# A vision block on one core: images 2 to 8 normalised beside the scan instead of ahead of it

## The diff under test

`normalise` now takes image 1 alone (8 slices). The slices of images 2 to 8 are made inside `scan`, one beside each of the first 56 passes, by a new task `norm` that works in token-major form: eight products centre 4 blocks of 128 tokens (the gate is folded into the centring matrix, on ScalarE), ScalarE copies the centred tokens out at once, squares them with a running sum, makes the inverse root, and scales them; four products turn them back and ScalarE applies the affine part. VectorE and GpSimd have no part in it. The convolution's products, three at a time in steps 14, 16 and 18, are spread over steps 13 to 18, and the first z product moves from step 20 to 21. Waits for the shared bank `prep_ps` follow the new order. The four passes-loops of `run` differ in whether they gate, slice and norm. The core of the diff:

```diff
+def over_first(eng, *stages):
+    most = max(lead for lead, _ in stages)
+    for s in range(-most, NS):
+        for lead, what in stages:
+            if 0 <= s + lead < NS:
+                what(0, s + lead)
...
-                over_slices(dve, (5, add), (1, scale), (0, shift))
+                over_first(dve, (5, add), (1, scale), (0, shift))
...
-        CONV_AT = ((14, 14, 14), (16, 16, 16), (18, 18, 18))
+        CONV_AT = ((13, 14, 14), (15, 16, 16), (17, 18, 18))
...
-        SLICE_AT, Z_AT = 15, (20, 22)
+        SLICE_AT, Z_AT = 15, (21, 22)
...
+        NORM_IN_AT, NORM_GATE_AT, CENTRE_AT, TOKENS_AT, SQUARE_AT, SCALE_AT = 2, 8, 9, 10, 11, 12
+        TURN_AT, NORM_OUT_AT, NORM_STORE_AT = 20, 21, 22
+        NORM_PASSES = 2 * (ITERS - CHUNKS)
...
             with eng.Fori(0, CHUNKS - 1) as it:
-                iteration(it, (False, False), (False, False))
-            iteration(CHUNKS - 1, (False, True), (False, False))
-            with eng.Fori(CHUNKS, ITERS) as it:
-                iteration(it, (True, True), (True, True))
+                iteration(it, (False, False), (False, False), True)
+            iteration(CHUNKS - 1, (False, True), (False, False), True)
+            with eng.Fori(CHUNKS, ITERS - CHUNKS) as it:
+                iteration(it, (True, True), (True, True), True)
+            with eng.Fori(ITERS - CHUNKS, ITERS) as it:
+                iteration(it, (True, True), (True, True), False)
...
# SyncE, conv(): the load of the normed tokens
+                        wait(sp, norm_stored, stored, not isinstance(pn, int) or pn > 1)
...
# SyncE, norm()
+                    if m == NORM_IN_AT:
+                        image, at = norm_slice(it, dr)
+                        free, = ready(p + 1)
+                        sp.wait_ge(centred, free)
+                        sp.dma_start(gate_now[:, :], gate_all[:, bass.ds(image, 1)]).then_inc(norm_in, 16)
+                        sp.dma_start(nh[:, :], d["act_scr"][image, :, bass.ds(at, SL)]).then_inc(norm_in, 16)
+                        sp.dma_start(nx[:, :], d["x_tok"][image, :, bass.ds(at, SL)]).then_inc(norm_in, 16)
+                    if m == NORM_STORE_AT:
+                        image, at = norm_slice(it, dr)
+                        made, = ready(p + 1)
+                        sp.wait_ge(norm_out, made)
+                        sp.dma_start(d["xn_scr"][image, :, bass.ds(at + HALO, SL)], nout[:, :]).then_inc(norm_stored, 16)
...
# TensorE, conv()
-                            if g == 0 and slicing:
+                            if g == 0 and beside[0]:
                                 pe.wait_ge(res_ready, pn - 1 - OUT_LAG)
+                            elif g == 0 and beside[1]:
+                                pe.wait_ge(tokens_out, pn - 1)
...
# TensorE, gate(): before the first z product
-                        pe.wait_ge(prep_out, NPREP * (k + OUT_LAG + 1) + 3)
+                        if norming:
+                            pe.wait_ge(norm_out, k + OUT_LAG)
+                        else:
+                            pe.wait_ge(prep_out, NPREP * (k + OUT_LAG + 1) + 3)
...
# TensorE, slice_out(): before the second sum of y
+                            elif norming:
+
+                                pe.wait_ge(tokens_out, k + OUT_LAG + 1)
...
# TensorE, norm()
+                    if m == CENTRE_AT:
+                        pe.wait_ge(norm_in, 48 * (p + 1))
+                        pe.wait_ge(centrer_gated, p + 1)
+
+                        pe.wait_ge(prep_out, NPREP * (p + 2))
+                        for j in range(NBLK):
+                            to, tok = prep_ps[:, j * C:(j + 1) * C], slice(j * P, (j + 1) * P)
+                            nc.tensor.matmul(to, nh[:, tok], gated_centrer[:, :], start=True, stop=False)
+                            mm = nc.tensor.matmul(to, nx[:, tok], w["centrer"][:, :], start=False, stop=True)
+                        mm.then_inc(centred, 1)
+                    if m == TURN_AT:
+                        pe.wait_ge(tokens_scaled, p + 1)
+
+                        pe.wait_ge(prep_out, NPREP * (p + 2) + 3)
+                        for j in range(NBLK):
+                            mm = nc.tensor.matmul(prep_ps[0:C, j * P:(j + 1) * P], ntok[:, j, :], w["ident"][:, :], start=True, stop=True)
+                        mm.then_inc(turned_back, 1)
...
# ScalarE, norm()
+                    if m == NORM_GATE_AT:
+                        act.wait_ge(norm_in, 48 * (p + 1))
+                        act.wait_ge(centred, p + 1)
+                        nc.scalar.activation(gated_centrer[:, :], w["centrer"][:, :], ACT.Copy, scale=gate_now[:, 0:1]).then_inc(centrer_gated, 1)
+                    if m == TOKENS_AT:
+                        act.wait_ge(turned_back, p + 1)
+                        act.wait_ge(centred, p + 2)
+                        nc.scalar.copy(ntok[:, :, :], prep_ps[:, 0:NBLK * C].rearrange("p (j c) -> p j c", j=NBLK)).then_inc(tokens_out, 1)
+                    if m == SQUARE_AT:
+                        act.wait_ge(tokens_out, p + 1)
+                        for j in range(NBLK):
+
+                            mm = nc.scalar.activation(squares[:, j, :], ntok[:, j, :], ACT.Square, accum_out=nstat[:, 0, j:j + 1])
+                        mm.then_inc(norm_step, 1)
+                    if m == SCALE_AT:
+                        act.wait_ge(norm_step, 3 * p + 1)
+                        nc.scalar.activation(nstat[:, 1, :], nstat[:, 0, :], ACT.Ln, bias=neps[:, 0:1], scale=1.0 / C).then_inc(norm_step, 1)
+                        act.wait_ge(norm_step, 3 * p + 2)
+                        nc.scalar.activation(nstat[:, 2, :], nstat[:, 1, :], ACT.Exp, scale=-0.5).then_inc(norm_step, 1)
+                        act.wait_ge(norm_step, 3 * p + 3)
+                        for j in range(NBLK):
+                            mm = nc.scalar.activation(ntok[:, j, :], ntok[:, j, :], ACT.Copy, scale=nstat[:, 2, j:j + 1])
+                        mm.then_inc(tokens_scaled, 1)
+                    if m == NORM_OUT_AT:
+                        act.wait_ge(turned_back, p + 2)
+                        act.wait_ge(norm_stored, 16 * (p + 1))
+                        nc.scalar.activation(nout[:, :], prep_ps[0:C, :], ACT.Identity, bias=w["lng"][:, 1:2], scale=w["lng"][:, 0:1]).then_inc(norm_out, 1)
...
```

More of the change, by code:

```diff
@@ L602, in _, with normalise @@
                 nc.scalar.mul(w["a"][:, :], w["a"][:, :], -1.0)
-def normalise(nc, d, gate):
+def normalise(nc, d, gate, w):
     RING = 8
@@ L617, in normalise @@
         one = sb("one", [C, C])
-        centrer = sb("centrer", [C, C])
-        lng = sb("lng", [C, 2])
+        centrer, lng = w["centrer"], w["lng"]
         eps = sb("ln_eps", [C, 1])
@@ L662, in load @@
                     sp.dma_start(x_in[:, r, :], d["x_tok"][b, :, s * SL:(s + 1) * SL]).then_inc(loaded[r], 16)
-                over_slices(sp, (0, load))
+                over_first(sp, (0, load))
                 sp.wait_ge(ln_set, 1)
@@ L669, in _ @@
                 for r in range(RING):
-                    sp.wait_ge(stored[r], 16 * (B * NS // RING))
+                    sp.wait_ge(stored[r], 16 * (NS // RING))
             @block.vector
@@ L717, in variance @@
                     nc.tensor.matmul(pv[s % NX][0:C, :], averager[:, :], sq[:, s % RING, :], start=True, stop=True).then_inc(var_ready, 1)
-                over_slices(pe, (3, centre), (1, variance))
+                over_first(pe, (3, centre), (1, variance))
             @block.scalar
@@ L743, in store, with scan @@
                     act.dma_start(xn[b, :, HALO + s * SL:HALO + (s + 1) * SL], xo[:, s % RING, :]).then_inc(stored[s % RING], 16)
-                over_slices(act, (4, square), (2, invert), (0, store))
-def scan(nc, d, w):
+                over_first(act, (4, square), (2, invert), (0, store))
+def scan(nc, d, w, gate_all):
     with ExitStack() as ctx:
@@ L768, in scan @@
         NDA, NSLOT, NHR, NHC = 4, 3, 4, 6
+        NBLK = SL // P
         dt_rep = pair("dt_rep", lambda n: sb(n, [P, 2, T]))
@@ L799, in scan @@
         res = sb("res", [C, SL])
+        nh = sb("nh", [C, SL])
+        nx = sb("nx", [C, SL])
+        gated_centrer = sb("gated_centrer", [C, C])
+        gate_now = sb("gate_now", [C, 1])
+        nstat = sb("nstat", [P, 3, NBLK])
+        neps = sb("neps", [P, 1])
+        ntok = sb("ntok", [P, NBLK, C])
+        squares = sb("squares", [P, NBLK, C])
+        nout = sb("nout", [C, SL])
         u_ps = [ctx.enter_context(nc.psum_tensor(f"u_ps{i}", [P, 2 * SL], F32)) for i in range(NSLOT)]
@@ L845, in scan @@
         out_stored = sem("out_stored")
+        norm_in = sem("norm_in")
+        centrer_gated = sem("centrer_gated")
+        centred = sem("centred_first")
+        tokens_out = sem("tokens_out")
+        norm_step = sem("norm_step")
+        tokens_scaled = sem("tokens_scaled")
+        turned_back = sem("turned_back_first")
+        norm_out = sem("norm_out")
+        norm_stored = sem("norm_stored_first")
         CARRY_AT = 10
```

(55 more changed lines are left out.)

2 lines of the change are left out of this document (1 added, 1 removed).

## What the kernel has to compute

```python
def _L0_conv_ref(x, ...):                     # x: (8, 96, 64, 64)
    residual = x
    h = _bn(x, bn1_gamma, bn1_beta, bn1_mean, bn1_var)
    h = conv_general_dilated(h, plk_filter, ..., feature_group_count=C)    # 17 x 17, depthwise
    h = jnp.einsum('bchw,dc->bdhw', h, pw_weight)
    h = gelu(_bn(h, bn2_gamma, bn2_beta, bn2_mean, bn2_var))
    p = h.mean(axis=(2, 3))
    a = sigmoid(relu(p @ se_w1.T + se_b1) @ se_w2.T + se_b2)
    return residual + gamma * h * a[:, :, None, None]

def _L1_conv_ref(x, ...):
    xh = jnp.transpose(x, (0, 2, 3, 1))
    mu, var = xh.mean(-1, keepdims=True), xh.var(-1, keepdims=True)
    xn = (xh - mu) * jax.lax.rsqrt(var + 1e-05) * ln_g + ln_b
    x_seq = xn.reshape(B, H * W, C)           # 4096 tokens of 96 channels
    out = _mamba(x_seq) + flip(_mamba(flip(x_seq, 1)), 1)
    return jnp.transpose(out, (0, 2, 1)).reshape(B, C, H, W)

def _mamba(x_seq, ...):                       # D_INNER 192, D_STATE 16, DT_RANK 6
    x, z = split(x_seq @ W_in)
    x = silu(causal_conv(x, conv_w, conv_b))  # 4 taps
    proj = x @ W_xproj
    dt = softplus(proj[..., :6] @ W_dt + b_dt)
    # h = exp(dt * A) * h + dt * B * x;  y = h . C + x * D, token by token
    y = selective_scan(x, dt, Bm, Cm, A, D)
    return y * silu(z) @ W_out
```

## Where the time went without the edit

| | |
|---|---|
| median of 3 runs | 5626.34 us |
| the profiled execution | 5622.07 us, span 5620.2 us |
| VectorE (DVE) busy | 5265.8 us, 94% of the span |
| GpSimd (POOL) busy | 4899.0 us, 87% |
| TensorE (PE) busy, weight loads (PEld) | 4417.3 us, 79%; 1176.0 us, 21% |
| ScalarE (ACT) busy | 3184.7 us, 57% |
| mean granted TensorE clock | 0.753 |

### Profiler output for the unedited kernel

The page is one execution under the profiler, slowest core; times in us unless marked ns, Lnnn a source line. Parts: engine busy times, 40 slices in busy tenths (PEclk is TensorE's granted clock), DMA queues, the critical chain, the costliest instruction groups (busy, mean ns, idle before and its releaser), DMA issues. The chain is left out here.

```text
span 5620.2 us, 74988 instructions
## 1 busy us (share of the span) xinstructions
PE 4417.3 (79%) x17412; PEld 1176.0 (21%) x17412; DVE 5265.8 (94%) x3821; ACT 3184.7 (57%) x5221; POOL 4899.0 (87%) x2361
## 2 busy tenths in 40 slices
PE   6878577778878787788887887878778887788887
PEld 4553111111111111111111111111111111111111
DVE  5556499999999999999999999999999999999997
ACT  2237455555555566555666555665555566655564
POOL 0020299999999999999999999999999999999998
PEclk9999776667777777777777777777777777777777
DMA  2238555556656556666656665666665665666666
GB/s 75 76 92 241 164 189 184 186 183 200 212 191 202 196 196 197 207 193 209 191 194 196 204 204 198 196 196 197 202 208 189 206 194 194 198 206 198 205 193 200
DMA packets 365955, 1062.74 MB, mean 189 GB/s; under 512 B 71396, under 2 KB 119926, under 8 KB 315340
## 3 DMA queue, kind: packets, MB, share of 16 engines
q1 hardware_dynamic: 355724, 1045.89, 57.8%
q10 hardware_dynamic: 8064, 14.16, 0.8%
q0 software_dynamic: 1984, 1.06, 0.1%
HBM read 849.20 MB, written 211.63 MB: 189 GB/s over the span
## 5 line engine op out<-in xcount | busy, mean ns | idle before, releaser
L1464 POOL TENSOR_TENSOR hc<-hring,c_rep 128x1024 f32<-128x1024 f32 x1541 | 3599.4, 2358 | 73.1 <-DVE hring L1419 69.6
L1419 DVE TENSOR_TENSOR_SCAN hring<-decay,carry,u_ps 128x1024 f32<-128x1024 f32 x1221 | 2833.8, 2346 | 0.0
L1170 PE MATMUL u_ps<-stack_b,w_spread 48*128 48x512 bf16 x2442 | 992.4, 495 | 1008.6 <-DVE hring L1419 1003.7
L1401 DVE TENSOR_TENSOR u_ps<-u_ps,u_rep 128x1024 f32<-128x1024 f32 x1221 | 1491.7, 1222 | 69.0 <-DMA u_rep<-u_scr 52.9
L1295 ACT ACTIVATE decay<-dt_rep,w_a 128x1024 f32<-128x1024 f32 x1222 | 1396.4, 1145 | 221.2 <-DVE hring L1419 208.1
L1188 PE MATMUL y_ps<-hc,w_gather 128*32 128x512 f32 x6144 | 1131.2, 818 | 0.0
L1295 ACT ACTIVATE u_ps<-dt_rep,w_a 128x1024 f32<-128x1024 f32 x322 | 359.3, 1116 | 1104.2 <-DVE hring L1419 1103.9
L1451 POOL TENSOR_TENSOR drive_p<-u_rep,b_rep 128x1024 f32<-128x1024 f32 x322 | 759.5, 2359 | 10.7 <-DMA u_rep<-u_scr 10.7
L1419 DVE TENSOR_TENSOR_SCAN hring<-u_ps,carry,drive_p 128x1024 f32<-128x1024 f32 x321 | 755.7, 2354 | 0.0
L1170 PEld LDWEIGHTS u_ps<-stack_b,w_spread 48*128 48x128 bf16 x2442 | 144.8, 100 | 2371.0 <-DVE hring L1419 2166.7
L1211 PE MATMUL prep_ps<-xn,w_conv 128*128 128x512 f32 x792 | 476.6, 749 | 27.2 <-DMA xn<-xn_scr 25.5
(11 more groups left out here) (148 smaller groups left out, 4044.3 us busy)
## 6 DMA issues: line engine op xcount, KB each, us to landing
dt_rep<-dt_scr SPq DMA_DIRECT2D x194, 1024.0 KB, 5.9
u_rep<-u_scr SPq DMA_DIRECT2D x194, 1024.0 KB, 8.0
c_rep<-bc_scr SPq DMA_DIRECT2D x260, 512.0 KB, 4.9
b_rep<-bc_scr SPq DMA_DIRECT2D x130, 512.0 KB, 4.3
xn<-xn_scr SPq DMA_DIRECT2D x132, 384.0 KB, 5.4
y_scr<-y_sb SPq DMA_DIRECT2D x768, 64.0 KB, 2.0
xn<-xn_scr SPq DMA_DIRECT2D x132, 256.0 KB, 4.7
dt_scr<-dt_sb SPq DMA_DIRECT2D x260, 128.0 KB, 2.1
```

The costliest lines, as they stand in the source:

```text
L1170: mm = nc.tensor.matmul(u_ps[nv % NSLOT][:, sl], w["spread"][:, q, :], upper(stack_b[drv][:, sl]), start=True, stop=True)
L1401: nc.vector.tensor_tensor(slot[:, :], slot[:, :], u_rep[r][:, b, :], ALU.mult).then_inc(drive_ready, 1)
L1419: nc.vector.tensor_tensor_scan(hring[nv % NHR][:, ::step], factor[:, ::step], term[:, ::step], carry[:, drv, nv:nv + 1], ALU.mult, ALU.add ...
L1464: nc.gpsimd.tensor_tensor(hc[nv % NHC][:, :], hring[nv % NHR][:, :], c_rep[q][:, :], ALU.mult).then_inc(c_applied, 1)
```

## Measured

Change in run time: -0.16%.

| | before | after |
|---|---|---|
| median us | 5625.99 (20 runs, 5623.46 to 5630.54) | 5617.14 (20 runs, 5613.71 to 5619.52) |
| ratio | | 0.9984, 95% interval [0.9978, 0.9991] |
| span of the profiled execution | 5620.2 us | 5617.6 us |
| VectorE busy | 5265.8 us, 94% | 5172.7 us, 92% |
| GpSimd busy | 4899.0 us, 87% | 4908.3 us, 87% |

The time fell by 8.9 us where 109 were forecast. Two groups of rows show why. The first gives VectorE's scaling in `normalise`, of the kernel after, with its first and last start; it answers to the earlier trace rows.

A forecast was written before the change was run, and what follows sets the result against it. VectorE was taken to bound the scan, with the normalisation ahead of it also on the path: 5626 - 120 saved + 11 of new waits = 5517 us, range 5504 to 5552; faster by over 0.2% was given 0.95.

The forecast's parts named there:

- The saving: Normalisation alone ahead of the scan: 56 of 64 slices leave that stage at 2.14 us each, 120 us saved.
- The added work: New slices beside the scan: ScalarE some 5 us a pass, TensorE 3 to 4 us, VectorE and GpSimd nothing.
- The step that failed: In the scan, TensorE's 15 us idle a pass takes the new work; 0.2 us in each of 56 passes reaches VectorE, 11 us.
- The handovers of the shared bank: Counter-case in the scan: handoffs delay drive products, VectorE stands 2.4 us a pass, 134 us, giving 5640 us; slower given 0.03.
- The spreading of the convolution: Convolution products in the scan: spreading gains next to nothing, since VectorE already waits only 0.7 us in 1000.

## Review

### Why the prediction was wrong

**The main cause.** The normalisation left its stage as forecast, but it came back at nearly full price as a wait of VectorE for TensorE, 2.00 us in each pass that normalises and 3.1 us in those of image 1. In step 9 (of the 24 steps of a pass) TensorE does a drive product (1.0 us), the gathering of y over the states (1.9 us) and the eight centring products (3.66 us) in one row, at 1.2 GHz, before it starts the next drive product, and VectorE gets there first. At that clock the step had room for 3.66 - 2.00 = 1.66 us of centring. With four of the eight left out and all else in place, the block took 1.96 us, the wait fell to 0.3 us, which is 1.96 - 1.66, and the kernel to 5517.2 us, 99.9 us less than the changed one.

**The saving: right.** It was put at 56 slices of 2.14 us, 120 us. The stage shrank by 121.9 us, and the first scan began 126.1 us sooner.

**The added work: too small for TensorE.** TensorE was to get 3 to 4 us a pass for twelve products. The eight centring products alone take 3.66 us and the four that turn the tokens back 1.1 to 2.0 us, so 4.8 to 5.7 us; TensorE's busy time a pass rose from 0.802 x 76.2 = 61.1 us to 0.839 x 78.3 = 65.7, by 4.6 us. ScalarE's rose from 45.3 to 49.4, by some 4 us, where 5 was said. The estimate used 623 ns for a product of 512 columns, but that row counts instructions, and the stage had 128 of them for 64 products. A float product shows as two, so one costs about twice the row's mean. The Trainium skill, page "FP8 and Floating Point Precision", section "TensorE Precision Notes", has "True FP32: 4 passes through PE array"; at 1.2 GHz this gives, as an estimate from that page, 4 x 96 columns = 0.32 us for one centring product, and the trace has 3.66 / 8 = 0.46 us, its weight load included.

**The step that failed: idle time taken as room.** The prediction set TensorE's 15 us of idle a pass against the new work and left 0.2 us a pass, 11 us in all, for VectorE. Measured: 2.0 us a pass and 3.1 in image 1, so 48 x 2.0 + 8 x 3.1 = 121 us in all. The idle was real, but it lay elsewhere in the pass: the changed kernel's trace still has TensorE idle for 3.5 us before step 0, 3.2 us before step 5 and 1.8 us before step 9. With three slots in PSUM the drive product can be one unit ahead only, so an idle stretch cannot be worked off beforehand. What a step can take is VectorE's time per unit plus that small lead. The kernel before had 0.7 us of waits in 1000 us, which says that the lead never ran out, not how near it came.

**The half clock was left out.** The duration for the new products came from the old stage, which ran at a granted clock of 1.00 (500 to 612 us of the kernel before). In step 9 the clock is 0.50 in all 56 passes that normalise: in the pass at 2388 us it falls 1.2 us into the pause in step 4 and is back at 1.0 some 27 us later. The Trainium skill, page "TensorE: Matmul & The Clock Gate", section "HAM oscillation — how this bites in real kernels", tells of a like thing, a clock halved again in each round of a loop by the wait between two groups of products; this trace agrees in that the clock falls anew in each pass, always ahead of step 9. By how much the full clock would shorten VectorE's wait in step 9 was not measured: with the pause in step 4 filled by three added products the clock fell in step 6 instead, still before step 9, and the kernel took 5620.1 us. An estimate from rows: the drive product and the gathering take 1.03 and 1.93 us at 0.50 and 0.62 and 1.06 at 1.0, the turning products 2.02 and 1.11; at the same share the centring would take 2.0 us instead of 3.66, so step 9 would be 2.9 us shorter and the wait of 2.0 us would be gone.

**The handovers of the shared bank: the wrong rival in words, the right price.** The prediction named as its strongest counter-case that handovers between TensorE and ScalarE hold the next drive product back by 2.4 us a pass. The wait came at 2.0, but not through the handover: ScalarE's last read before the centring ended 1.7 us before it began, and halving the products alone brought the wait down to 0.3 us. That the two prices lie close is chance.

**Moving the block does not free it.** With the centring split over steps 9 and 10, or put whole into step 10, the kernel took 5610.4 and 5608.2 us. The passes without gated slices got back to 75.3 to 75.6 us, near the 75.2 of before; in the others the wait moved to the sum of y, which had to move one step on as well (1.4 and 1.8 us), and the pass stayed at 78.5. With that sum put ahead of the gathering the kernel took 5582.4 us. Putting the 1.9 us of skip products (D x, added to y) two steps later made it 5636.3 us, with new waits at two other drive products. These runs suggest that TensorE's queue is near its limit over most of steps 5 to 13.

**The clock decides what the stretch costs.** In the kernel with the sum ahead of the gathering, 48 passes do the same work in the same order, and VectorE's wait at the drive product of step 13 is 0.36 us where the clock is back at 1.0 8.5 us behind the start of the centring, and 1.76 us where it comes back at 11.9 us. The split kernel's wait at the sum of y grows in the same way, from 0.21 to 1.37 us, as the return shifts from 8.3 to 10.9 us. So the work in steps 9 to 12 counts at the clock that it meets. Why the passes of several of these kernels settle at 78.5 us is not shown.

**The spreading of the convolution: near nothing was forecast.** The convolution's products had been spread from three steps to six. With that undone the kernel took 5629.5 us, so it is worth 12 us, more than the whole measured gain of 8.9 us.

**Left open.** The longer passes and the shorter stage nearly cancel (122 saved, 122 to 124 given back); the 8.9 us between the medians is not broken down further. In the profiled executions the stage before `normalise` also ended 6 us sooner, in code that the change does not touch.

### What to carry to other kernels

Before work is put beside a loop, lay the bottleneck's cadence against the helper's queue step by step, with the durations at the clock that the helper has in that step: idle time summed over a pass is no room where the lead is one unit. A block can be tried out by halving it in place, which prices it at once. Where passes of one kernel do the same work and wait differently, set their waits against the granted clock of each. Count the instructions of a row against the operations in the code before its mean is used as the price of one.

### What the runs showed of the hardware

The granted clock changed within each pass of 78 us. In the pass at 2388 us of the changed kernel it fell from 1.0 to 0.50 about 1.2 us into a pause of 3.2 us, with a pause of 1.2 us ahead of that; in images 2 to 7 the fall came between 1.1 and 4.4 us behind the start of the same pause. With that pause filled it fell two steps later, in one pass behind pauses of only 0.43 and 0.62 us, as one of 1.70 us began. In the pass at 2388 us it was back at 1.0 some 27 us after it fell.

Eight gathering products of 512 columns on 32 columns of the array took 1.93 us at 0.50 and 1.06 at 1.0, a float product of 128 x 128 on 512 columns 2.07 and 1.12 us. With a drive product (1.03 and 0.62 us) they make 5.0 us at 0.50 and 2.8 at 1.0, on either side of the 3.4 us that VectorE takes from one of its multiplies to the next. One kernel with the same work in each pass had passes of 76.8 to 78.6 us, by when the clock came back.
